# Attention with row-tiled heads, its maximum subtracted in PSUM, in a one-layer transformer tower on one Trainium2 core

## The chip, the cores and the metric

The kernel runs on one NeuronCore of a Trainium2 chip, as one program. The metric is device time in microseconds, from launch to the end of the core. Three runs of the kernel before took 438.0, 438.5 and 439.53 us, a median of 438.5. One core has five engines that run side by side and wait for each other by semaphores: TensorE (PE), VectorE (DVE), ScalarE (ACT), GpSimd (POOL) and SyncE (SP), the last for DMA.

## The reference

The input is 16 sequences of 128 token ids; the model width is 128. Everything is fp32. Cut to what matters here:

```python
h = embed_and_layernorm(ids)                        # (16, 128, 128)
# attention block, applied to a layer norm of h, with a residual
Q, K, V = proj(W_q), proj(W_k), proj(W_v)           # 8 heads of 16
scores = einsum('bhtd,bhsd->bhts', Q, K) / sqrt(16)
attn = softmax(scores, axis=-1)                     # with the row maximum subtracted
ctx = einsum('bhts,bhsd->bhtd', attn, V)
y = ctx.reshape(B, T, D) @ W_o.T + x
h1 = layernorm(y) (and the tower's residual)
# hierarchical mixture of experts on a layer norm of h1
c1: top 2 of 8 groups; c2: top 2 of 8 experts in each group; softmax weights
out = sum over groups and experts of c1 * c2 * (relu(x @ W1 + b1) @ W2 + b2)
```

Each token thus goes to 4 of 64 experts.

## The kernel before

It has three stages on the time line. First the embedding: ids are turned into one-hot rows, and all 16 sequences are embedded and normed into `h`. Then attention, sequence by sequence, and beside it, for groups of CH=4 sequences (a chunk, c), the layer norm after attention, the router and the dispatch of each token's row to four rows of a DRAM table by indirect DMAs. Last the experts: 128 tiles of 128 rows, each transposed, multiplied by its expert's two matrices and scattered back, and the sum of four picks. The order of the work is written by hand, one program for each engine; there is no scheduler. Semaphores tell one engine how far another is.

Attention for a sequence b: `x_transpose` and `qkv` (PE) make the transposed queries and keys of all 8 heads as one 128x128 block each, ahead by two sequences. GpSimd's `keys` multiplies the key block by a mask for each head, so that the product with the full query block gives one head's scores; two products of 512 columns (`scores`) fill the banks S0 and S1. DVE's `maxima` takes the negated row maximum of each head, ACT's `exps` does eight exponentials with that maximum as bias, `probs_transpose` turns the eight blocks keys-first, `probsT_copy` copies them out of PSUM, and `context` multiplies them by the values in four column strips. `context_back` turns the result, `normed_context` (DVE) divides by the sum, `context_out` and `out_proj` bring it through W_o, and `residual` (DVE) adds the input.

The post-processing of chunk c-1 is spread over the four sequences j=0..3 of chunk c in DVE's `chunk`: j=0 `attention_moments` and `hidden`, j=1 `hidden_moments` and `hidden_inv_std`, j=2 `first_picks`, j=3 `second_picks`, `pair_weights`, `first_rows` and `placing`. On ACT j=2 has `hidden_normed` and `xfT_copy`, on PE j=2 `router_rows` and `router_logits`, j=3 `router_ranks`. In PE's `chunk` of before, `out_proj(b-1)` stands right behind `context(b)`. GpSimd's `dispatch(c)` issues 16 indirect DMAs for a chunk and reads one buffer, `payload`, which ACT (`payloads`) and DVE (`placing`) may fill again only when the chunk before has been dispatched.

## Time and profile before

| | |
|---|---|
| median of 3 runs (range) | 438.5 us (438.0 to 439.53) |
| span of the profiled execution | 437.1 us; the page gives no time beyond it |
| busy: PE / DVE / ACT / POOL | 285.1 / 301.5 / 185.4 / 253.7 us |
| busy, share of the span | 65% / 69% / 42% / 58% |
| chain that ended last | PE 28%, DVE 21%, issue 14%, POOL 13%, SP's queue 10%, DMA 7%, ACT 5% |
| mean granted TensorE clock | 0.820 of full speed |

A span is the time from the first to the last instruction. The granted clock is TensorE's, as a share of full speed; it has two levels, 1.0 (2.4 GHz) and 0.5 (1.2 GHz), and a stretch shows their mean. In a row of the time line the columns are: start, length (both us), engine, line of the kernel, operation, what it writes and from what, and how often it stands there in a run; in brackets how long the engine was idle before and what ended that. PE shows two records for one fp32 matmul and one for a transpose; PEld is its weight load. `stage_area` holds all buffers of a stage. The line numbers are those of the listing above.

### The profile page before, as it was taken

To read this page: it belongs to the slowest core of one execution; us is meant where nothing else is said; L and a number is where in the kernel's file an instruction comes from. 1 tells how busy PE (TensorE), PEld (TensorE's weight loads), DVE (VectorE), ACT (ScalarE), POOL (GpSimd) and SP (SyncE) were. 2 spreads that over 40 slices of the span, in tenths; PEclk is the share of its full clock that TensorE was granted. 3 is DMA by queue.
4 is the path that set the end of the run, shared out by engine and by line. 5 is a ranking of instruction groups with operands and counts; after the bars stand their busy time and mean duration, and the time that the engine had idled before them with its cause. 6 is when DMAs were issued, how large, how long until landed. Compare 5 with 4: busy or idle time off the path is not lost.

```text
span 437.1 us, 8925 instructions
## 1 busy us (share of the span) xinstructions
PE 285.1 (65%) x1995; PEld 228.9 (52%) x1996; DVE 301.5 (69%) x999; ACT 185.4 (42%) x567; POOL 253.7 (58%) x310
## 2 busy tenths in 40 slices
PE   2626879696759667513100597989999999989700
PEld 1523545454436443402000586979889898878500
DVE  4998854969895889794820375768778787666227
ACT  2002677664656474422200254546556565543100
POOL 6003323322487748887577276777777777777700
PEclk9976899896896796655555699999999999999555
DMA  3899990000001000101144455555333333221076
GB/s 56 216 349 353 348 300 3 0 2 1 0 31 43 24 8 26 51 25 56 37 129 121 96 137 118 138 130 131 89 91 81 89 90 92 73 50 31 3 246 234
DMA packets 57940, 44.79 MB, mean 102 GB/s; under 512 B 9068, under 2 KB 53704, under 8 KB 57912
## 3 DMA queue, kind: packets, MB, share of 16 engines
q1 hardware_dynamic: 48504, 34.33, 28.3%
q0 software_dynamic: 6144, 8.56, 6.3%
q10 hardware_dynamic: 3264, 1.59, 1.3%
q8 instruction: 10, 0.16, 0.2%
q14 instruction: 18, 0.15, 0.1%
HBM read 30.46 MB, written 18.16 MB: 111 GB/s over the span
## 4 chain that ended last, share of the span: by engine, by line
PE 28%; DVE 21%; issue 14%; POOL 13%; SPq 10%; DMA 7%; ACT 5%; POOLq 0%; ACTq 0%; DVEq 0%
PE M L724 8%; POOL dispatched_rows L474 7%; PE PT L714 5%; PE M L714 4%; SPq L324 4%; SPq L318 3%; POOL expert_outputs L515 3%; PE S L580 3%; PE S L707 3%; DMA experts<-expert_outputs 2%; POOL stage_area L426 2%; ACT stage_area L799 2%; DMA expert_outputs<-stage_area 2%; DMA stage_area<-dispatched_rows 1%; DVE h L1101 1%
## 5 line engine op out<-in xcount | busy, mean ns | idle before, releaser
L515 POOL DMA_INDIRECT expert_outputs<-stage_area x128 | 125.8, 983 | 47.6 <-issue 29.7
L946 ACT ACTIVATE stage_area<-PT,stage_area 128x128 f32<-128x128 f32 x128 | 46.9, 367 | 78.5 <-PE PT L714 78.1
L724 PE MATMUL M<-experts,stage_area 128*128 x512 | 79.0, 277 | 0.4
L426 POOL TENSOR_TENSOR stage_area<-stage_area,head_mask 128x512 f32<-128x512 f32 x32 | 34.2, 1089 | 73.7 <-ACT stage_area L790 73.7
L474 POOL DMA_INDIRECT dispatched_rows<-payload,pick_row x64 | 63.2, 988 | 22.1 <-issue 18.6
L724 PEld LDWEIGHTS M<-experts,stage_area 128*128 128x128 f32 x512 | 67.6, 192 | 1.1 <-issue 1.1
L707 PE MATMUL S<-ident,stage_area 128*128 128x128 f32 x128 | 37.3, 291 | 34.8 <-DMA stage_area<-dispatched_rows 29.3
L1410 DVE TENSOR_SCALAR stage_area<-M,stage_area 128x128 f32<-128x128 f32 x128 | 44.9, 351 | 21.7 <-PE M L724 18.8
L1399 DVE COPY stage_area<-S 128x128 f32<-128x128 f32 x128 | 36.1, 282 | 33.5 <-PE S L707 33.3
L939 ACT COPY stage_area<-experts 128x258 f32 x128 | 50.7, 398 | 19.7 <-issue 12.7
L714 PE MATMUL PT<-stage_area 128*128 128x128 f32 x256 | 53.5, 291 | 0.0
L714 PE MATMUL M<-stage_area 128*128 128x128 f32 x256 | 51.8, 284 | 0.0
L1403 DVE TENSOR_SCALAR stage_area<-M,stage_area 128x128 f32<-128x128 f32 x128 | 44.9, 351 | 9.3 <-PE M L714 7.6
L580 PE MATMUL S<-stage_area 128*128 128x512 f32 x64 | 40.2, 762 | 4.0 <-POOL stage_area L426 2.5
L714 PEld LDWEIGHTS PT<-stage_area 128*128 128x128 f32 x256 | 40.8, 199 | 0.9
L714 PEld LDWEIGHTS M<-stage_area 128*128 128x128 f32 x256 | 40.9, 199 | 0.0
L707 PEld LDWEIGHTS S<-ident,stage_area 128*128 128x128 f32 x128 | 18.3, 143 | 40.8 <-issue 26.0
L799 ACT ACTIVATE stage_area<-S,stage_area 128x128 f32<-128x128 f32 x128 | 36.9, 389 | 4.9 <-DVE stage_area L1162 4.9
L589 PE MATMUL PT<-ident,stage_area 128*128 128x128 f32 x128 | 24.4, 333 | 7.8 <-ACT stage_area L799 7.6
L1162 DVE TENSOR_REDUCE stage_area<-S 128x4 f32<-128x512 f32 x32 | 21.1, 685 | 10.0 <-PE S L580 9.5
L589 PEld LDWEIGHTS PT<-ident,stage_area 128*128 128x128 f32 x128 | 18.2, 172 | 11.0 <-ACT stage_area L799 10.9
L580 PEld LDWEIGHTS S<-stage_area 128*128 128x128 f32 x64 | 14.4, 251 | 16.6 <-issue 12.7
(205 smaller groups left out, 463.5 us busy)
## 6 DMA issues: line engine op xcount, KB each, us to landing
experts<-in_L_ffn_W_dram SPq DMA_DIRECT2D x16, 1024.0 KB, 12.0
stage_area<-dispatched_rows SPq DMA_DIRECT2D x128, 66.0 KB
experts<-expert_outputs SPq DMA_DIRECT2D x4, 1024.0 KB, 9.0
dispatched_rows<-pad_rows SPq DMA_DIRECT2D x57, 66.0 KB, 2.5
expert_outputs<-stage_area POOLq DMA_INDIRECT x128, 2.2
dispatched_rows<-payload,pick_row POOLq DMA_INDIRECT x64, 2.3
out_dram<-h ACTq DMA_DIRECT2D x4, 256.0 KB, 3.2
dispatched_rows<-pad_rows ACTq DMA_DIRECT2D x8, 66.0 KB, 3.5
```

Of the source, the lines that this page charges most:

```text
L426: nc.gpsimd.tensor_tensor(k_heads[:, j % 2, 4 * k:4 * k + 4, :], qkT[:, j % 2, 1:2, :].broadcast_to([P, 4, P]), head_mask[:, 4 * k:4 * k + ...
L474: nc.gpsimd.indirect_dma_start(x_rows, bass.IndirectOffsetOnAxis(ap=pick_row[:, q, j:j + 1], axis=0), payload[:, q, j, :], None).then_inc( ...
L515: nc.gpsimd.indirect_dma_start(y_rows, bass.IndirectOffsetOnAxis(ap=x_t[:, r, D:D + 1].bitcast(U32), axis=0), y_t[:, r, :], None, bounds_c ...
L580: nc.tensor.matmul(S[k][:, :], qkT[:, j % 2, 0, :], k_heads[:, j % 2, 4 * k:4 * k + 4, :].rearrange("p h s -> p (h s)"), start=True, stop= ...
L707: nc.tensor.transpose(x_bank[r % 2][:, 0:128], x_t[:, r, 0:D], ident[:]).then_inc(s("xT_t_ps"), 1)
L714: nc.tensor.matmul(h_bank[k][r % 2][:, 0:128], w1[:, k, :], xT_t[:, r % 2, :], start=True, stop=True).then_inc(s(f"h_ps{k}"), 1)
L724: ins = nc.tensor.matmul(y_bank[r % 2][:, 0:128], hT_t[:, r % 2, k, :], w2[:, k, :], start=(k == 0), stop=(k == FC - 1))
L799: ins = nc.scalar.activation(probs[:, j % 2, 4 * k + i, :], S[k][:, 128 * i:128 * i + 128], ACT.Exp, bias=neg_max[:, j % 2, 4 * k + i:4 * ...
L939: nc.scalar.copy(w_now[:, r % W_BUFS, :], experts[:, bass.ds(e, 1), 0:FF + FC].squeeze(1)).then_inc(s("w1_now"), 1)
L946: nc.scalar.activation(hT_t[:, r % 2, 0, :], h_bank[0][r % 2][:, 0:128], ACT.Relu, bias=w_now[:, r % W_BUFS, FF:FF + 1]).then_inc(s("hT0"), 1)
L1403: V.tensor_scalar(hT_t[:, r % 2, 1, :], h_bank[1][r % 2][:, 0:128], w_now[:, r % W_BUFS, FF + 1:FF + 2], 0.0, ALU.add, ALU.max).then_inc(s ...
L1410: V.tensor_scalar(y_t[:, r, :], y_bank[r % 2][:, 0:128], x_t[:, r, D + 1:D + 2], None, ALU.mult).then_inc(s(f"y_tile{r % 2}"), 1)
```

## The change

The head masks, GpSimd's `keys` and the transposes of probabilities go. The query and key weights are laid out so that head i of four sits in its own strip of 32 partitions (16 used, 16 zero), and the eight heads are two groups g of four strips. Queries and keys are formed for a pair of sequences (256 columns), each in two products. The scores of a head are then a product with 32 contracted rows in strip i, into bank i of a PSUM tensor of four banks: eight products for the maxima. DVE reduces them; the negated maxima are turned on PE (`max_turned`) and copied (`max_copy`). Then the scores are formed a second time with keys as rows (`scores_turned`), and a second product, of a selecting matrix `pick_max` and the turned maxima, adds the negated maximum in PSUM. ACT does the exponential of two banks at once, straight into the layout that `context` reads. The loops are written out; the input ring is 6 deep; `yn` is gone and the hidden state is written to `h` directly; beta and dispatch follow one another on GpSimd. `out_proj`, `router_logits` and `xfT_copy` stand elsewhere in their engines' order.

```diff
@@ gpsimd
+            for i in range(HQ):
+                for g in range(HB):
+                    nc.gpsimd.affine_select(out=pick_max[:, g, :], in_=pick_max[:, g, :], compare_op=ALU.not_equal,
+                                            fill=1.0, base=-(32 * i + g), pattern=[[0, P]], channel_multiplier=1
+                                            ).then_inc(s("max_set"), 1)
...
-            keys(0, 0)
-            keys(1, 1)
-            with pool.Fori(0, NCH - 2) as c:
-                for j in range(CH):
-                    keys(c * CH + j + 2, j)
...
+            for c in range(NCH):
+                add_picked(c)
+                if c + 2 < NCH:
+                    add_beta(c + 2)
+                if c < NCH - 1:
+                    combine_weights(c)
+                dispatch(c, rows)
@@ tensor
+            def scores_for_max(b):
+                pe.wait_ge(s("kT"), b // 2 + 1)
+                for half in range(2):
+
+                    ge(pe, "probs", 2 * b - 1 + half)
+                    for g in range(HB):
+                        for i in (2 * half, 2 * half + 1):
+                            ins = nc.tensor.matmul(scores[:, i, 128 * g:128 * g + 128], head(qT, b, i, g),
+                                                   head(kT, b, i, g), start=True, stop=True)
+                    ins.then_inc(s("scores"), 1)
...
+            def scores_turned(b):
+                pe.wait_ge(s("nmT"), b + 1)
+                for half in range(2):
+                    pair = (2 * half, 2 * half + 1)
+                    for g in range(HB):
+                        for i in pair:
+                            nc.tensor.matmul(scores[:, i, 256 + 128 * g:384 + 128 * g], head(kT, b, i, g),
+                                             head(qT, b, i, g), start=True, stop=False)
+                        for i in pair:
+                            ins = nc.tensor.matmul(scores[:, i, 256 + 128 * g:384 + 128 * g],
+                                                   pick_max[32 * i:32 * i + 32, g, :],
+                                                   nmT[32 * i:32 * i + 32, b % 2, :], start=False, stop=True)
+                    ins.then_inc(s("scoresT"), 1)
...
+            def batch(b):
+                c, j = b // CH, b % CH
+                more = b + 1 < B
+                if more:
+                    scores_for_max(b + 1)
+                if b > 0:
+                    context_out(b - 1)
+                context(b)
+                if more:
+                    max_turned(b + 1, b)
+                if c > 0 and j == 2:
+                    router_rows(c - 1)
+                context_back(b)
+                if b % 2 == 0 and b + 2 < B:
+                    pair_queries(b // 2 + 1)
+                if b % 2 == 1 and more:
+                    pair_values(b // 2 + 1)
+                if b > 0:
+                    out_proj(b - 1)
+                if more:
+                    scores_turned(b + 1)
+                if b % 2 == 0 and b + 2 < B:
+                    pair_keys(b // 2 + 1)
+                if b % 2 == 1 and b + 3 < B:
+                    pair_turned(b // 2 + 2)
+                if c > 0 and j == 2:
+                    router_logits(c - 1)
+                if c > 0 and j == 3:
+                    router_ranks(c - 1)
@@ scalar
+            def exps(b):
+                for half in range(2):
+                    act.wait_ge(s("scoresT"), 2 * b + half + 1)
+                    nc.scalar.activation(probsT[:, b % 2, 2 * half:2 * half + 2, :, :].rearrange("p i g t -> p i (g t)"),
+                                         scores[:, 2 * half:2 * half + 2, 256:512], ACT.Exp).then_inc(s("probs"), 1)
@@ vector
             def residual(b, j):
 
-                ge(dve, "y_norm", b - CH + 1)
+                ge(dve, "h1_here", b // CH)
                 dve.wait_ge(s("o_ps"), b + 1)
-                V.tensor_tensor(y[:, j, :], M0[:, 256:384], xa[:, j, :], ALU.add).then_inc(s("y"), 1)
+                V.tensor_tensor(y[:, j, :], OB[:, 256:384], xa[:, b % XA_RING, :], ALU.add).then_inc(s("y"), 1)
```

The order of DVE's steps in a sequence is as before. What moves stands on PE and ACT, most of all in the third sequence of a chunk (j=2). On PE before, in that sequence (M are the banks M0 to M3, S those of the scores; L615 `context_out`, L601 `context`, L619 `out_proj`, L627 `router_rows`, L569 to L571 `qkv`, L608 `context_back`, L634 `router_logits`; rows of register work lie between where lines are left out):

```order
L615 MATMUL M<-ident,stage_area 128x128
L601 MATMUL M<-stage_area 32x128 x8
L619 MATMUL M<-w_T,stage_area 128x128
...
L627 MATMUL M<-ident,xf 128x128
L569 MATMUL M<-stage_area,w_T 128x128
L570 MATMUL M<-stage_area,w_T 128x128
L571 MATMUL M<-w_T,stage_area 128x128
L608 MATMUL M<-ident,stage_area 128x128 x2
L634 MATMUL M<-g,xfT 128x72 x4
```

And now (`turned` and `context` are banks; L591 `max_turned`, L644 `router_rows`, L622 `context_back`, L554 `pair_queries`, L636 `out_proj`, L599 and L602 the second forming with its subtraction):

```order
L630 MATMUL turned<-ident,stage_area 128x128
L614 MATMUL context<-stage_area 32x128 x8
L591 MATMUL turned<-ident,stage_area 128x128
L644 MATMUL routed<-ident,xf 128x128 x4
L622 MATMUL context<-ident,stage_area 128x128 x2
L554 MATMUL projected<-stage_area,w_qk 128x256 x2
L636 MATMUL turned<-w_T,stage_area 128x128
L599 MATMUL scores<-stage_area 128x128 x2
L602 MATMUL scores<-stage_area,pick_max 128x128 x2
```

The output projection moved from right behind the context to behind the transposes of the maxima and the queries; three more such pairs of rows of the second forming and the keys follow before `router_logits`, which before came two transposes after `qkv`. On ACT before, in the same sequence (L840 `hidden_normed`, L799 `exps`, L815 `context_copy`, L790 and L793 `qkv_copy`, L845 `xfT_copy`):

```order
L840 ACTIVATE xf<-yn,shift,rstd 128x128 x4
L799 ACTIVATE stage_area<-S,stage_area 128x128 x4
L815 COPY stage_area<-M 128x256
L790 COPY stage_area<-M 128x256
L793 COPY stage_area<-M 128x8x16
L845 COPY xfT<-M 128x512
L799 ACTIVATE stage_area<-S,stage_area 128x128 x4
```

And now (L834 `max_copy`, L867 `hidden_normed`, L819 `queries_copy`, L839 `exps`, L872 `xfT_copy`):

```order
L846 COPY stage_area<-context 128x256
L834 COPY stage_area<-turned 128x128
L867 ACTIVATE xf<-h,shift,rstd 128x128 x4
L819 COPY stage_area<-projected 128x512
L839 ACTIVATE stage_area<-scores 128x512 x2
L872 COPY xfT<-routed 128x512
```

The four normings stand behind the copy of the maxima, and the copy for the router behind both exponentials, where it stood between them.

## Rows read from the trace of the kernel before

**Rows 1.** Busy time by stretch: stretch, length, busy (instructions), granted clock, DMA share, GB/s.

```profile
56.00:73.46 17.46, 13.84 (x101) 8.96 (x100) 7.23 (x20) 13.71 (x47) 7.33 (x7) 1.00 0.51 162
73.46:110.44 36.98, 28.16 (x202) 18.30 (x203) 30.81 (x101) 22.13 (x73) 9.61 (x9) 0.86 0.00 1
110.44:154.09 43.65, 31.51 (x194) 20.34 (x189) 34.62 (x102) 23.88 (x77) 30.58 (x36) 0.77 0.07 25
154.09:191.21 37.12, 22.97 (x153) 14.28 (x145) 32.60 (x100) 19.06 (x58) 27.97 (x39) 0.72 0.09 30
191.21:219.32 28.11, 4.61 (x27) 3.39 (x27) 20.30 (x85) 6.51 (x14) 19.46 (x25) 0.50 0.12 39
219.32:240.70 21.38, 1.01 (x4) 0.34 (x4) 2.53 (x14) 1.02 (x3) 16.78 (x19) 0.50 0.47 127
```

The five busy times of a row are those of PE, PEld, DVE, ACT and POOL.

**Rows 2.** Time line, DVE, the maxima of sequences 5 to 8.

```profile
73.46 0.69 DVE L1162 TENSOR_REDUCE stage_area<-S 128x4 f32<-128x512 f32 x1 [2.58 <-PE S L580]
...
82.77 1.28 DVE L1162 TENSOR_REDUCE stage_area<-S 128x4 f32<-128x512 f32 x2
...
90.31 1.29 DVE L1162 TENSOR_REDUCE stage_area<-S 128x4 f32<-128x512 f32 x2
...
98.85 1.29 DVE L1162 TENSOR_REDUCE stage_area<-S 128x4 f32<-128x512 f32 x2
```

**Rows 3.** Time line, one POOL product and small DVE operations beside POOL's work.

```profile
76.53 2.04 POOL L426 TENSOR_TENSOR stage_area<-stage_area,head_mask 128x512 f32<-128x512 f32 x2 [4.15 <-ACT stage_area L790]
76.57 1.02 DVE L997 SCALAR_TENSOR_TENSOR nt_b<-nt_b 128x4 f32<-128x4 f32 x1
...
87.41 0.16 DVE L997 SCALAR_TENSOR_TENSOR nt_b<-nt_b 128x4 f32<-128x4 f32 x1
...
102.73 0.92 DVE L1261 TENSOR_TENSOR w_pair<-top 128x36 f32<-128x36 f32 x1
...
122.84 4.09 DVE L998 SCALAR_TENSOR_TENSOR var<-nt_s,nt_b 128x4 f32<-128x4 f32 x1
```

**Rows 4.** Time line, DVE, the residual in j0 and j1 of the first such chunk.

```profile
75.49 0.29 DVE L1180 TENSOR_TENSOR y<-M,stage_area 128x128 f32<-128x128 f32 x1 [0.48 <-PE M L619]
...
83.97 0.28 DVE L1180 TENSOR_TENSOR y<-M,stage_area 128x128 f32<-128x128 f32 x1
```

**Rows 5.** Time line, PE: scores (512 columns), context in column strips, output projection.

```profile
72.30 1.98 PE L580 MATMUL S<-stage_area 128*128 128x512 f32 x4
...
74.32 0.64 PE L601 MATMUL M<-stage_area 128*32 128x128 f32 x16
...
74.89 0.49 PE L619 MATMUL M<-w_T,stage_area 128*128 128x128 f32 x2
```

**Rows 6.** Time line, ACT: exponentials, copies of 512 and 128 columns, normings.

```profile
74.58 1.15 ACT L799 ACTIVATE stage_area<-S,stage_area 128x128 f32<-128x128 f32 x4
...
77.91 1.10 ACT L808 COPY stage_area<-PT 128x512 f32<-128x512 f32 x2
...
78.89 0.28 ACT L786 COPY stage_area<-M 128x128 f32<-128x128 f32 x1
...
90.41 1.65 ACT L840 ACTIVATE xf<-yn,shift,rstd 128x128 f32<-128x128 f32 x4
```

**Rows 7.** Time line, the router's logits on PE and DVE's first pick.

```profile
94.40 1.08 PE L634 MATMUL M<-g,xfT 128*128 128x72 f32 x8 [0.58 <-ACT xfT L845]
...
95.58 0.46 DVE L1236 TENSOR_REDUCE top<-M 128x36 f32<-128x288 f32 x1 [1.19 <-PE M L634]
```

**Rows 8.** Time line, PE, eight transposes at half clock and at full.

```profile
85.21 2.33 PE L589 MATMUL PT<-ident,stage_area 128*128 128x128 f32 x8
...
95.32 1.04 PE L589 MATMUL PT<-ident,stage_area 128*128 128x128 f32 x8
```

**Rows 9.** Chain of waits: first and last of its 15 dispatches of the last chunk.

```profile
219.32 0.98 POOL dispatched_rows L474
...
237.15 0.97 POOL dispatched_rows L474
```

512 lines of the change are left out of this document (235 added, 277 removed).

## The prediction

> **What bounds the kernel now.** I read the chain of waits first: through the attention stage it hops between PE, ACT, DVE and POOL, so no engine alone is full there; after that it is dispatch (from 219.32 us [rows 9]), then the expert tiles. The busy time by stretch [rows 1] gives the stages. In each row the reader is to compare DVE's busy time with the length. Sequences 0 to 3 have nothing but attention, and DVE is busy 7.2 of 17.5 us: a loop of latencies. The next three stretches also carry, on DVE, the layer norm and routing of the four sequences before; it is busy 30.8 of 37.0, 34.6 of 43.7 and 32.6 of 37.1 us. There DVE paces the loop. After them come the last chunk's routing (28.1 us, nearly all one DVE chain) and its dispatch; both and the expert stage keep their instructions, so what the change is worth is the time from 56.0 to 191.2 us.
>
> The starts of the maxima [rows 2] cut the first post-processing chunk (sequences 4 to 7) into four intervals, the last ending at 110.44 [rows 1]: 9.31, 7.54, 8.54 and 11.59 us, 36.98 in all. I call them j0 to j3, and M the start of the maxima in each.
>
> Part of them is DVE held up while POOL works on SBUF. A tiny operation of 0.16 us takes 1.02 us when it begins just after POOL's head-mask product did, and one took 4.09 us while POOL went from its keys into the combine weights [rows 3]. In this chunk five operations are stretched, the first and the last of them in the rows, by 0.86 to 0.72 us, 4.0 in all, and 0.6 us are small ones and a gap: 4.6 us.
>
> **Removed.** The key products on POOL: two of about 1.0 us a sequence, and with them the stretching, 4.6 us in this chunk. Eight transposes of probabilities a sequence and their two ACT copies (1.10 us), four small exponentials a half instead of one wide one: eight at 1.15 us for four [rows 6] become two of 512 elements, which the copies of that size in rows 6 put at about 0.6 us each. ACT drops from 3.4 to 1.2 us a sequence here. ACT is not the bound in the chunks, so this counts only in the latency below.
>
> **Added on PE.** An fp32 product is two records. Four records of 512 columns take 1.98 us and two of 128 columns 0.49 [rows 5]; with a for 512 columns and c for the end of the last, 4a+c = 1.98 and a/2+c = 0.49, so a is 0.43 and c 0.28. A 128x512 score product is then 0.86 us, a 128x128 one 0.22, and 0.2 to 0.3 pass until the last result stands. The new kernel has 8 products with 32 contracted rows for the maxima and 16 more, keys first, for the exponentials. If two row strips run side by side, the maxima's 4 products of a half take 0.43+0.2 us and the 8 of the second forming take 0.85+0.2 us, the other half 0.85 later at most. If all run one behind another, 0.86+0.2 and 1.7+0.2. For side by side speak the column-strip products [rows 5]: eight in 0.64 us, where 8 times 0.22 would be 1.76. They are no proof, since their weights have 32 columns. I take side by side and keep the other as a rival.
>
> **The loop of latencies (sequences 1 to 3).** From the maxima's start M, warm: both reductions 1.3; their transpose 1.35 to 1.62; its copy on ACT 0.28 [rows 6], to 2.0; meanwhile PE turns the context back (two transposes, 0.22) and in an even sequence forms queries for a pair (two products of 256 columns, 0.43 each), in an odd one values (0.44), then the output projection 0.22. So the second forming starts at 2.75 (even) or 2.3 (odd), its first half is exponentiated 1.7 later; in an even sequence the pair's keys (0.86) stand ahead of the next scores. Next maxima: even 2.75+1.7+0.86+0.7 = 6.0, odd 2.3+1.7+0.3+0.75, the 0.3 for two input norms ahead of the exponentials on ACT: 5.05, and with hand-overs 6.1 and 5.25. Two odd and one even: 16.6 us against 17.46 [rows 1]. Gain 0.9. That the scores are formed from one copy of the banks keeps the loop serial, as before.
>
> **The chunks with post-processing.** Here the order counts (the pieces of order above).
> - Residual. DVE's residual of the sequence before now waits for an output projection that stands behind this sequence's maxima, their transpose and the query or value products. Before, it started at M+2.03 in j0 and M+1.20 in j1 [rows 4]. Now: projection out at 2.75+0.25 = 3.05 (j0), 2.6 (j1). All of DVE's post-processing is queued behind it: +1.0 and +1.4.
> - Router, j2. ACT's copy of the maxima is ahead of the four normings (1.65 us [rows 6]), which end at M+3.6; row transposes to 3.95; context, queries, projection to 5.2; second forming 5.2 to 6.9, exponentials to 7.6, and only behind these the copy of the transposed rows (512 columns again, 0.6) to 8.2; logits 8.3 to 9.4, eight records in 1.08 us [rows 7]. In the trace the first pick began at 95.58, which is M+5.27 [rows 2, 7]. DVE's next maxima are queued behind the picks: +4.1, less 0.2 of stretching counted above.
> - j3. Second picks go first, so residual costs nothing. But POOL now adds picked rows, adds beta and makes the combine weights in one go just while DVE places rows. The bounds are nothing and the 4.09 us of rows 3; I take 2.0.
> - Payload copies, two and two, stand beside PE's work; the dispatch of a chunk (16 at 1.27 us: the 15 on the chain begin over 17.83 us [rows 9]; with the landing some 23 us) starts 3 us into the second sequence of a chunk and must end before the placing of the fourth writes, 29 us on: not late at this pace.
>
> Warm sum for a chunk: 36.98-4.6+1.0+1.4+3.9+2.0 = 40.7 us.
>
> **The clock.** The granted clock was 0.86, 0.77 and 0.72 in the three stretches [rows 1], a mix of full speed and half: eight transposes took 1.04 us at full and 2.33 us (with a pause in them) at half [rows 8]. While DVE finishes an interval PE stands still, as it had before the slow transposes, so I let half of the new PE path run at half clock. Cold costs 1.6 (j0), 1.2 (j1) and 2.2 (j2); half of it is 2.5 a chunk: 43.2. The last chunk has no pair ahead in j2 (-1.7) and no maxima in its last sequence (-1.3): 40.2.
>
> **Sum.** 2 x 43.2 + 40.2 = 126.6, against 36.98+43.65+37.12 = 117.75: +8.9. Less 0.9 from the first sequences: +8.0. Prologue: products for a pair instead of one sequence before the first scores, and more memory sets on POOL. DVE still has the norms of the other twelve sequences to finish between the first and the second maxima, and covers both; if that cover were short, at most +1.7. Tail: nothing. 437.1+8.0 = 445.1 us of span. The profiled execution's page gives no time beyond its span; the median of the runs, 438.5, lies 1.4 above, which I carry over: 446.5.
>
> The Trainium skill ("TensorE: Matmul & The Clock Gate", Part 3) says that matmuls in different row groups run concurrently and gives 3.07x for four strips, but for moving operands of 512 columns; in Part 2 it adds that a 32x128 weight load takes as long as a 128x128 one. Here N is 128. By the first rule the sum stands as it is; by the second the rival below holds.
>
> **Rivals.**
> 1. *Weight loads run one behind another.* The logits products move only 72 columns, yet their eight records take 1.08 us [rows 7], (1.08-0.28)/7 = 0.11 us apart, where 72/512 of 0.43 would be 0.06: there the load of 128 weight columns sets the pace. If row strips share one path for loads, 16 and 32 records at 0.107 make 1.7 and 3.4 us. The first sequences' intervals become 7.2, 8.3, 7.2 = 22.7 (+6.1 on the sum above), and j2 grows by 1.7 warm, 3.4 cold: about +2.7 in each of three. 446.5+14.2 = 461.
> 2. *DVE's relief decides (faster).* If the residual and the logits come no later than before (PE and ACT ahead, a warm clock), a chunk loses its stretching and gets POOL's 2 us: 34.4, 35 and some 33 us; the middle one cannot be under about 35, since dispatch holds the placing (3+23 us from the second sequence, and j0 before it). 102 to 105 in place of 117.75, with the 0.9: 438.5-14 = 425. It decides from the point where the added waits of a chunk (6.3 us warm) fall below what the trace's stretching costs, 4.6 in the first chunk and more in the second, which is 6.7 us longer. Half of it gives 432. For it speaks DVE's high busy share; against it the fixed order on PE and ACT.
> 3. *Both cancel.* Warm throughout: 40.7x2+37.7 = 119.1, +1.4-0.9: 439.
>
> **Chances.** Forecast 0.46 (own range 441 to 453); rival 1 0.20; rival 2 0.26; rival 3 0.08. The measurement tells about 0.3% (1.3 us) from no change. Rival 2 is faster; rival 3 I split, 0.06 same and 0.02 slower. Faster 0.26, same 0.06, slower 0.68. The range cuts the outer half of rival 2 and of rival 1: 429 to 462.
>
> **What would show it.** The residual's idle time waiting for the output projection, 1 us or more in even sequences; DVE idle before the first pick 2.5 us or more, released by the logits; starts of the maxima in the first chunk 10, 8, 13, 12 apart; no DVE operation of 4 us in the second sequence of a chunk; eight row-strip products for the maxima in about 0.65 us a half and not above 1.1. I am wrong if the intervals of a chunk sum to under 37 us, or if the first sequences' intervals are 7 us and more.

## The result, and the profile after

The changed kernel takes 459.1 us (median; 456.3 to 460.8) beside 438.6 us (438.0 to 439.5) for the kernel before on the same chip: a ratio of 1.045, 95% interval 1.039 to 1.051. It is slower by 20.5 us. Forecast were 446.5 us and +8.0. The sign held, and so did the whole range of 429 to 462 us; the forecast's own range of 441 to 453 us and its size did not. Executions of one kernel can differ by some per cent together with the granted clock; where they fall into groups, the ratio is that of the faster group.

The profiled execution spans 458.8 us against 437.1, 21.7 more. The page of the changed kernel, its busy times, and the granted clock in 40 slices of 11.5 us, in tenths of full speed:

```profile
span 458.8 us, 9686 instructions
PE 304.8 (66%) x2587; PEld 261.0 (57%) x2588; DVE 283.1 (62%) x999; ACT 160.9 (35%) x435; POOL 223.6 (49%) x286
PEclk9965569959587557855555559999999999999655
```

DVE, ACT and POOL all have less to do than before (301.5, 185.4 and 253.7 us); only PE has more (285.1). By busy time alone this reads as an even trade. The stretches say where the time went. They answer to [rows 1]: the second interval (M1 to M2), the next three, the three chunks, the last chunk's routing. Columns: stretch, length, busy time of PE, PEld, DVE, ACT, POOL with instructions, granted clock, DMA share, GB/s.

```profile
50.20:61.19 10.99, 10.08 (x78) 7.31 (x76) 4.36 (x22) 3.01 (x6) 0.00 (x0) 0.50 1.09 347
61.19:80.39 19.20, 17.75 (x228) 13.89 (x230) 6.82 (x18) 10.18 (x25) 1.27 (x1) 0.90 0.16 50
80.39:123.49 43.10, 32.15 (x359) 24.67 (x355) 28.50 (x102) 16.36 (x40) 6.03 (x12) 0.76 0.00 1
123.49:172.32 48.83, 36.30 (x334) 29.18 (x334) 28.68 (x103) 17.42 (x42) 21.68 (x28) 0.64 0.07 23
172.32:214.02 41.70, 24.94 (x239) 19.52 (x239) 26.25 (x102) 14.33 (x33) 20.50 (x27) 0.66 0.08 27
214.02:241.00 26.98, 4.61 (x27) 3.39 (x27) 19.17 (x85) 4.64 (x10) 17.41 (x21) 0.50 0.12 40
```

The second interval of the kernel before, at full clock:

```profile
48.79:56.02 7.23, 5.92 (x59) 3.89 (x59) 5.38 (x22) 4.66 (x16) 2.07 (x2) 1.00 1.10 348
```

In the first chunk DVE was busy 30.8 of 37.0 us before and is busy 28.5 of 43.1 now: it waits. The three chunks take 43.1, 48.8 and 41.7 us against 37.0, 43.7 and 37.1. The others: the second maxima start at 50.20 (48.79 before, +1.4), the second interval takes 10.99 (7.23, +3.8), the next three 19.20 (17.44, +1.8); the last chunk's routing gives 1.1 back.

The time line of the changed kernel in the third sequence of the first chunk (its maxima at 96.52) shows both waits that were forecast. Start, duration, engine, line, in brackets the idle time before and who ended it:

```profile
98.53 1.65 ACT L867 ACTIVATE xf<-h,shift,rstd 128x128 f32<-128x128 f32 x4
100.92 1.80 PE L554 MATMUL projected<-stage_area,w_qk 128*128 128x256 f32 x4
102.56 0.39 PE L636 MATMUL turned<-w_T,stage_area 128*128 128x128 f32 x2
103.05 0.29 DVE L1210 TENSOR_TENSOR y<-turned,stage_area 128x128 f32<-128x128 f32 x1 [5.25 <-PE turned L636]
104.52 1.13 PE L561 MATMUL projected<-stage_area,w_qk 128*128 128x256 f32 x4
105.13 0.58 ACT L872 COPY xfT<-routed 128x512 f32<-128x512 f32 x1
105.86 1.08 PE L651 MATMUL routed<-g,xfT 128*128 128x72 f32 x8 [0.20 <-ACT xfT L872]
106.87 0.74 PE L583 MATMUL scores<-stage_area 32*128 32x128 f32 x16
107.05 0.46 DVE L1264 TENSOR_REDUCE top<-routed 128x36 f32<-128x288 f32 x1 [2.95 <-PE routed L651]
```

The residual (L1210) waits 5.25 us for the output projection (L636) behind the pair's queries (L554); the first pick waits 2.95 us for logits (L651) that stand behind the second forming and the pair's keys (L561). All eight row-strip products of the maxima (L583, 16 records) take 0.74 us: faster than the 0.65 us that was forecast for each half of them.

### The profile page after: what moved, and what is told of

Same layout as the page of the kernel before. It is cut to its first block, busy times and chain, and to the rows that moved or that the text cites. A ratio compares the mean times of both kernels' runs of the same rounds, so it can differ in the third digit from the quotient of the medians.

```text
span 458.8 us, 9686 instructions
## 1 busy us (share of the span) xinstructions
PE 304.8 (66%) x2587; PEld 261.0 (57%) x2588; DVE 283.1 (62%) x999; ACT 160.9 (35%) x435; POOL 223.6 (49%) x286
## 3 DMA queue, kind: packets, MB, share of 16 engines
q10 hardware_dynamic: 3264, 1.59, 1.3%
## 4 chain that ended last, share of the span: by engine, by line
PE 40%; DVE 26%; issue 11%; SPq 8%; POOL 6%; DMA 5%; ACT 2%; POOLq 0%; ACTq 0%; DVEq 0%
PE scores L737 4%; PE routed L747 4%; DVE stage_area L1191 4%; PE context L747 4%; POOL dispatched_rows L473 3%; SPq L327 3%; PE scores L599 3%; PE projected L554 3%; POOL expert_outputs L499 3%; PE scores L730 2%; SPq L321 2%; DVE h L1466 2%; PE scores L602 2%; PE turned L737 2%; PE projected L737 2%
## 5 line engine op out<-in xcount | busy, mean ns | idle before, releaser
L973 ACT ACTIVATE stage_area<-scores,stage_area 128x128 f32<-128x128 f32 x128 | 47.0, 367 | 77.4 <-PE scores L737 77.0
L730 PE MATMUL scores<-ident,stage_area 128*128 128x128 f32 x128 | 37.1, 290 | 34.7 <-DMA stage_area<-dispatched_rows 26.7
L1421 DVE COPY stage_area<-scores 128x128 f32<-128x128 f32 x128 | 36.1, 282 | 33.8 <-PE scores L730 32.8
L737 PE MATMUL scores<-stage_area 128*128 128x128 f32 x256 | 53.5, 291 | 0.1
L737 PEld LDWEIGHTS scores<-stage_area 128*128 128x128 f32 x256 | 41.1, 200 | 0.8 <-issue 0.2
L747 PE MATMUL routed<-experts,stage_area 128*128 x256 | 39.9, 279 | 0.6 <-issue 0.3
L747 PE MATMUL context<-experts,stage_area 128*128 x256 | 39.6, 278 | 0.0
L747 PEld LDWEIGHTS routed<-experts,stage_area 128*128 128x128 f32 x256 | 34.1, 193 | 1.3 <-issue 1.3
L747 PEld LDWEIGHTS context<-experts,stage_area 128*128 128x128 f32 x256 | 34.0, 194 | 0.2 <-issue 0.2
L1191 DVE TENSOR_REDUCE stage_area<-scores 128x4 f32<-128x512 f32 x32 | 20.5, 683 | 14.5 <-PE scores L583 14.5
L1432 DVE TENSOR_SCALAR stage_area<-context,stage_area 128x128 f32<-128x128 f32 x64 | 22.4, 351 | 10.8 <-PE context L747 10.2
L599 PE MATMUL scores<-stage_area 32*128 32x128 f32 x256 | 28.6, 371 | 0.4 <-ACT stage_area L834 0.4
L602 PE MATMUL scores<-stage_area,pick_max 32*128 32x128 f32 x256 | 26.6, 340 | 0.0
L839 ACT ACTIVATE stage_area<-scores 128x512 f32<-128x512 f32 x32 | 18.7, 597 | 21.3 <-PE scores L602 21.3
```

The source lines that it names most:

```text
L599: nc.tensor.matmul(scores[:, i, 256 + 128 * g:384 + 128 * g], head(kT, b, i, g), head(qT, b, i, g), start=True, stop=False)
L602: ins = nc.tensor.matmul(scores[:, i, 256 + 128 * g:384 + 128 * g], pick_max[32 * i:32 * i + 32, g, :], nmT[32 * i:32 * i + 32, b % 2, :], ...
L730: nc.tensor.transpose(x_bank[r % 2][:, 0:128], x_t[:, r, 0:D], ident[:]).then_inc(s("xT_t_ps"), 1)
L737: nc.tensor.matmul(h_bank[k][r % 2][:, 0:128], w1[:, k, :], xT_t[:, r % 2, :], start=True, stop=True).then_inc(s(f"h_ps{k}"), 1)
L747: ins = nc.tensor.matmul(y_bank[r % 2][:, 0:128], hT_t[:, r % 2, k, :], w2[:, k, :], start=(k == 0), stop=(k == FC - 1))
L973: nc.scalar.activation(hT_t[:, r % 2, 0, :], h_bank[0][r % 2][:, 0:128], ACT.Relu, bias=w_now[:, r % W_BUFS, FF:FF + 1]).then_inc(s("hT0"), 1)
```

## The experiments

Each names its intervals by the starts of the maxima, M: the first to fourth interval of a chunk are j0 to j3 of the forecast. All times are medians; the kernel before took 439.1 to 439.6 us beside them. A number such as 1.030 is the ratio to that kernel, with its 95% interval. "Warm" is at full clock, "cold" at half. Intervals and waits are read from one profiled execution of each kernel.

**Three orders, one at a time.** *x_resid* moves two calls on DVE:

```diff
+ if c > 0 and j == 1: hidden_moments(c - 1)
+ normed_context(b)
  if b > 0:
      residual(b - 1, (j - 1) % CH)
      residual_stats(b - 1, (j - 1) % CH)
  if c > 0 and j == 0: attention_moments(c - 1)
- if c > 0 and j == 1: hidden_moments(c - 1)
- normed_context(b)
```

> Edit of the changed kernel: VectorE does the normalised context (and in the second sequence of a chunk the hidden moments) first and the residual behind them; nothing else moves. Theory A (VectorE stands idle because the residual waits for an output projection that is late in TensorE's order): in the changed kernel this idle time is 33.2 us over 15 residuals, of which the attention loop needs only part on its path; behind the context the residual should wait under 1 us each, and the first two intervals of each of three chunks shorten by 1 to 1.5 us each: 6 to 8 us less, 451 to 453 us. Rival B (the loop is paced by TensorE's own work at half clock, keys first scores 3.1 us and pair products 2 us, and VectorE's waits only fill its slack): 458 to 460 us, the idle time turns up before the maxima instead.

452.3 us, 1.030 (1.025 to 1.035): 6.8 less. At full clock the second interval of a chunk falls from 7.6 to 5.9 us (chunk 2), and the residual there waits for nothing:

```profile
132.85 0.21 DVE L1199 RECIPROCAL stage_area<-context 128x8 f32<-128x8 f32 x1
133.31 0.28 DVE L1210 TENSOR_TENSOR y<-turned,stage_area 128x128 f32<-128x128 f32 x1
135.88 1.28 DVE L1191 TENSOR_REDUCE stage_area<-scores 128x4 f32<-128x512 f32 x2
```

Theory A holds in time and for the second intervals. The first ones gave only 0.4 to 0.8 us, and residuals there still wait up to 1.7 us for the projection, in third intervals up to 1.3. Of the 8.7 us between the two profiles, 3.7 lie ahead of the chunks, most of it in a stretch whose length varies with the clock (below).

*x_router* moves, in the third sequence, ACT's four norms ahead of the copy of the maxima, its copy of the turned rows ahead of the exponentials, and on PE:

```diff
  out_proj(b - 1)
+ router_logits(c - 1)
  scores_turned(b + 1)
  pair_keys(b // 2 + 1)
- router_logits(c - 1)
```

> Edit of the changed kernel, third sequence of a chunk only: ScalarE does the four hidden norms before its copy of the turned maxima, its copy of the turned rows stands ahead of the exponentials, and TensorE forms the router logits ahead of the second forming of the scores. Theory A (logits come late because they stand behind the second forming, the pair's keys and the exponentials): VectorE's idle time before its first pick, 2.95, 5.59 and 5.19 us, falls under 1 us, the third interval drops from 13.5 and 16.3 us by 3 to 4.5 us each and the last chunk by about as much: 9 to 12 us less, 447 to 450 us. Rival B (TensorE's work at half clock paces the interval): the norms (1.65 us) and logits (1.1 us warm, 1.8 cold) now stand ahead of the second forming and lengthen the path by 2 to 3.5 us, which eats the gain: 457 to 460 us.

Its executions fall into two groups, four from 437.5 to 443.0 us and six from 448.3 to 450.9, with clocks of 0.80 to 0.84 and 0.77 to 0.78; the profiled one is of the second. The ratio of the first group is 1.001 (0.997 to 1.005), some 20 us back, more than theory A had; the second group is 10 us below the changed kernel, as theory A had it. In the profiled one the chunks take 40.8, 44.0 and 37.3 us, and the third intervals 11.5 and 11.8 us, not 13.5 and 16.3; the first pick no longer waits, but starts right behind the residual, which is now the late one:

```profile
144.65 0.29 DVE L1210 TENSOR_TENSOR y<-turned,stage_area 128x128 f32<-128x128 f32 x1 [5.41 <-PE turned L636]
145.62 0.46 DVE L1264 TENSOR_REDUCE top<-routed 128x36 f32<-128x288 f32 x1
```

*x_shift* does each of a pair's four steps (turned inputs, queries, keys, values) one place earlier, so that keys stand where queries stood (ACT's copies move with them; here only PE's order, shortened):

```diff
- b even: pair_queries | scores_turned | pair_keys
- b odd:  pair_values  | scores_turned | pair_turned
+ b even: pair_keys    | scores_turned | pair_values
+ b odd:  pair_turned  | scores_turned | pair_queries
```

> Edit of the changed kernel: the four steps for a pair of sequences (turned inputs, queries, keys, values) are each done one place earlier, so that in an even sequence keys stand where queries stood and values where keys stood, in an odd one the turned inputs where values stood and queries where the turned inputs stood. The copy of the keys on ScalarE no longer stands between the exponentials and the next scores. Theory A (the next scores wait for that copy, idle 3.4 us over the kernel, and for the key products, 1.1 us warm and 2.1 us at half clock, ahead of it): the even intervals shorten by 0.7 warm to 1.5 us cold, 7 of them, and the odd ones by about 0.3: 6 to 12 us less, 447 to 453 us. Rival B: the same products stand on TensorE all the same, the queries of an odd sequence now take the place of the keys, and what an even interval gains an odd one loses: 457 to 461 us.

460.3 us, 1.048 (1.043 to 1.053): no gain. At full clock the intervals become 6.0 and 6.0 us where they were 7.35 and 5.3. The even one had really waited for keys and their copy, which the forecast left out:

```profile
72.54 1.13 PE L561 MATMUL projected<-stage_area,w_qk 128*128 128x256 f32 x4
73.70 0.59 ACT L823 COPY stage_area<-projected 128x512 f32<-128x512 f32 x1 [0.45 <-PE projected L561]
74.34 0.74 PE L583 MATMUL scores<-stage_area 32*128 32x128 f32 x16 [0.68 <-ACT stage_area L823]
```

(This time line is of the changed kernel.) But a pair gains only 0.65 us, and the second pair's queries now delay the second maxima by 2.6 us (52.77 for 50.20). Rival B's time holds.

**Both orders at once** (*y_resid_router*).

> Both orders at once: the residual behind the normalised context, and the router's norms, rows and logits ahead of the second forming. Theory A (two separate places at which VectorE's queue waits for something late in the order of TensorE and ScalarE): the gains add, 6 to 7 us for the residual and 10 to 20 for the router, 436 to 443 us, chunks of about 40, 42 and 36 us. Rival B (the loop of latencies and TensorE's clock are next at once): what one edit gives the other no longer can, 446 to 451 us.

441.8 us, with executions from 430.4 to 447.3 us, too far apart for a ratio. Profiled at 441.2: chunks of 35.7, 40.8 and 37.4 us. The median lies in theory A's range, but with this spread that shows little. The gains add in the first chunk, where the clock was 1.00 in the first three intervals; in the second and third chunk it was 0.50 in the first interval, which took 11.4 us against 8.3 in the first chunk.

**GpSimd's block in the fourth interval.** The block is what GpSimd does in one go beside the placing: picked rows, beta, combine weights. *x_pool* issues the whole dispatch ahead of it:

```diff
+ dispatch(c, rows)   # all chunks but the last
  add_picked(c); add_beta(c + 2); combine_weights(c)
- dispatch(c, rows)   # stays there in the last chunk
```

> Edit of the changed kernel: in the first three chunks GpSimd issues the 16 dispatch transfers before it adds the picked rows, adds beta and makes the combine weights; in the last chunk the order stays. Theory A (the block of GpSimd work stretches VectorE's placing: 1.49 and 1.17 us for products that take 0.41 alone, 2.0 us in all in the fourth interval): the three fourth sequences lose about 1.5 us each, 3 to 4.5 us less, 454 to 456 us, and the 1.49-us product falls to about 0.45. Rival B (the fourth interval is set by late picks and ranks, and what is moved stretches other VectorE work in the next chunk as much): 458 to 460 us.

484.9 us, 1.106 (1.099 to 1.112): 26 us more, which neither theory had. The fourth intervals fall to 12.3 and 12.3 us from 13.5 and 14.6, but the next first pick must not overwrite what the combine weights read, and they stand behind 16 transfers:

```profile
158.78 0.46 DVE L1267 TENSOR_REDUCE top<-routed 128x36 f32<-128x288 f32 x1 [13.77 <-POOL combine L465]
```

*y_plus_pool*, on top of both orders, puts only six transfers ahead.

> As the run with both orders, and GpSimd issues the first six of the 16 dispatch transfers of a chunk before it adds beta and makes the combine weights, the other ten behind them, so that this work no longer stands beside VectorE's placing, and is still done long before the next first pick. Theory C (stretching by GpSimd in the fourth interval, about 2 us a chunk as forecast; with the whole dispatch ahead the two fourth intervals were 12.3 us in place of 13.5 and 14.6): 1 to 2 us less in each of two chunks, 2 to 4 us below the run with both orders. Rival: the block moves beside the next chunk's residuals and moments and stretches those as much: no difference beyond 1.5 us.

442.1 us, 1.005 (1.001 to 1.010) of the kernel before: no measurable difference from the run without it. Profiled, the fourth interval fell by 1.4 and 0.6 us, but the third interval of chunk 2 rose from 9.9 to 12.5, since the first pick now waits 4.5 us for the combine weights (below). *x_interleave* cuts the block into single operations with a transfer between each two, in the changed kernel alone.

> The changed kernel with GpSimd's beta and combine weights cut into single operations with one dispatch transfer between each two, behind the first two transfers of the chunk. Theory C (an unbroken run of GpSimd operations holds VectorE's neighbouring operation for as long as the run lasts, 1 to 3 us; single ones hold it 0.6 us at most): the fourth interval falls from 13.5 and 14.6 by 1 to 2 us and no VectorE operation of the next interval takes over 1.5 us: 3 to 5 us less, 454 to 456 us. Rival: the transfers wait for the payload copies (13.4 and 13.8 us in the changed kernel), so the pieces land beside the second and third sequence of the next chunk, where the first pick waits for the combine weights: 458 us or more.

460.0 us, 1.043 (1.038 to 1.049), executions 457 to 466: the rival holds. Its profile is of the longest execution. There the fourth intervals are 12.4 us both, as with the block gone; but the transfers waited 17.8 us for ACT's payload copies, and the pieces landed where the next sequences need them (second interval of chunk 2: 10.8 us, one 0.17-us operation taking 1.91).

What the block costs where it meets DVE is best seen in two kernels with both orders. Between the same operations, without POOL beside them (*y_plus_fill*):

```profile
120.24 1.14 DVE L1246 SCALAR_TENSOR_TENSOR h<-y,rstd,h 128x128 f32<-128x128 f32 x4
```

and with POOL's beta and combine weights beside them (*z_best*):

```profile
117.94 4.26 DVE L1242 SCALAR_TENSOR_TENSOR h<-y,rstd,h 128x128 f32<-128x128 f32 x4
118.38 1.00 POOL L473 DMA_INDIRECT dispatched_rows<-payload,pick_row  x1 [0.30 <-issue]
119.40 1.28 POOL L436 TENSOR_TENSOR h<-h,bet_a 128x512 f32<-128x512 f32 x1
120.62 0.64 POOL L458 TENSOR_TENSOR combine<-oh,w_pair 128x256 f32<-128x256 f32 x1
```

The same four operations take 3.1 us longer, and one of them has nearly all of it. All 16 operations of this line in *z_best*, as shortest, median and longest in ns:

```profile
L1242 DVE SCALAR_TENSOR_TENSOR h<-y,rstd,h x16: 338/347/3472, 83.9 to 192.3; 128x128 f32<-128x128 f32 x16
```

The one of 3.47 us is longer than any single GpSimd operation beside it (1.28 us). The Trainium skill ("SBUF — State Buffer", section "SBUF: two separate sides") says that a VectorE operation with two SBUF inputs and a GpSimd one that reads SBUF share a port pair, that whichever starts first holds it for the whole instruction and that the other blocks. The rows agree in kind; in length they do not, since the wait lasted over several GpSimd operations, and the measurement decides.

**The kernel before, with its keys off GpSimd** (*b_no_keys*): `k_heads[:, j % 2, 4*k:4*k+4, :]` becomes `[..., 0:8]`, so that nearly all of the masked keys are left out.

> The kernel before, with GpSimd's masked keys cut from 4x128 to 4x8 elements a piece from the third sequence on (the rest of the masked keys is stale: this part of the computation is left out), all waits kept. It prices what the change removes from GpSimd by itself. Theory R (the stretching of VectorE's work by GpSimd's keys, 4.6 us in the first chunk and more in the second, is on the path, as the forecast's sum took it): 10 to 14 us less, 425 to 429 us. Rival S (VectorE's queue waits as often for others in the old order, and the shorter operations only lengthen its idle time): at most 4 us less, 435 to 438 us. The 4.09-us operation in the second chunk should be gone in both.

425.0 us, 0.967 (0.962 to 0.972): 14 us less. Theory R holds. The three chunks:

```profile
72.55:105.49 32.94, 26.22 (x206) 17.06 (x204) 26.55 (x102) 22.30 (x73) 2.97 (x9) 0.95 0.00 1
105.49:141.14 35.65, 26.37 (x169) 17.27 (x170) 28.88 (x101) 23.17 (x74) 23.64 (x36) 0.86 0.09 30
141.14:176.91 35.77, 21.80 (x159) 14.35 (x157) 29.43 (x100) 20.41 (x60) 25.83 (x41) 0.78 0.10 32
```

They are 4.0, 8.0 and 1.4 us shorter than in the kernel before [rows 1]. So the keys off GpSimd are worth 14 us by themselves, and the rest of the change costs some 34.

**The clock.** *x_fill* gives PE products of the identity with itself while it would wait for the maxima:

```diff
  context(b)
+ if more and b > CH:
+     for _ in range((14, 2, 2, 8)[j]):
+         nc.tensor.matmul(PB[:, 384:512], ident[:], ident[:], start=True, stop=True)
  max_turned(b + 1, b)
```

> The changed kernel with nothing but products of the identity with itself on TensorE while it waits for the next maxima, in sequences 5 to 14: 14, 2, 2 and 8 by place in the chunk. They compute nothing that is used. Theory D (part of the excess of the last two chunks is half clock behind VectorE's post-processing): the intervals behind the fourth place fall from 10.3 and 10.0 to about 8.3 us, those of the third place by 1 to 3 us, 452 to 455 us in all. Rival: those intervals are set by VectorE's queue, 458 to 461 us.

450.8 us, 1.026 (1.021 to 1.031): 8.3 less, more than expected, but not where. First two stretches of the changed kernel (first and third interval of chunk 2):

```profile
123.49:133.81 10.32, 8.24 (x78) 6.56 (x78) 6.34 (x32) 3.90 (x9) 0.00 (x0) 0.70 0.01 2
141.41:157.71 16.30, 13.68 (x90) 10.74 (x90) 5.00 (x13) 5.29 (x12) 12.26 (x13) 0.56 0.16 53
```

and the same two with the products, then the whole of chunk 2 (48.83 us at 0.64 without them):

```profile
117.84:128.17 10.33, 7.96 (x82) 6.18 (x82) 6.36 (x32) 4.28 (x9) 0.00 (x0) 0.83 0.01 2
135.77:149.52 13.75, 11.28 (x104) 8.89 (x105) 5.01 (x14) 5.23 (x12) 10.40 (x12) 0.88 0.16 53
117.84:161.67 43.83, 34.16 (x386) 27.59 (x386) 28.58 (x104) 17.32 (x42) 21.66 (x28) 0.92 0.08 26
```

The first interval did not move; the third gave 2.5 us and the fourth 2.5 (14.6 to 12.2). Chunk 1 fell from 43.1 to 41.7 us, chunk 2 from 48.8 to 43.8 and chunk 3 not at all (41.9), where the products hardly raised the clock (0.66 to 0.68). In this pair of profiles 4.3 us more lie ahead of the chunks, where both kernels are the same: the second interval took 8.0 in place of 11.0. That stretch has the same instructions in several kernels here and took 7.4 to 11.0 us, at clocks of 0.84 down to 0.50.

*y_plus_fill* adds the products to both orders and the six transfers, here in the first chunk too.

> As the run with the six transfers ahead, and TensorE multiplies the identity by itself into an unused quarter of the projection's bank while it would wait for the next maxima: 14, 2, 2 and 8 products of 128 columns in the first to fourth sequence of the later chunks (in a kernel that has none there, TensorE waits 5.4 us in the first and 2.9 to 6.6 us in the fourth). They compute nothing that is used. Theory D (half clock behind these waits lengthens the loop, 2 to 3 us an interval): the granted clock of the chunks rises from about 0.7 to 0.85 or more and the time falls by 4 to 8 us. Rival: at half clock 14 products take about 6 us instead of 3.1, TensorE comes late to the maxima, and the time rises by 2 to 5 us.

441.7 us, 1.005 (1.002 to 1.008): no gain in time, though the clock of the whole span rose to 0.84 and the first intervals of chunks 2 and 3 fell from 9.5 and 11.4 to 8.1 us at a clock of 1.00. Chunk 3 took 37.2 us at 0.84, where it had taken 40.6 at 0.58. What ate it: the 14 products also stood in the first chunk, where PE has no wait, 11.0 us in place of 8.3. And with six transfers ahead of the combine weights, these came late too. In its time line DVE's first pick waits for them, GpSimd waits for ACT's payload copies, which the program does two and two in the sequences behind, then DVE waits for a transfer to land:

```profile
136.79 0.46 DVE L1269 TENSOR_REDUCE top<-routed 128x36 f32<-128x288 f32 x1 [4.48 <-POOL combine L465]
162.61 0.98 POOL L473 DMA_INDIRECT dispatched_rows<-payload,pick_row  x1 [11.74 <-ACT payload L886]
188.68 0.25 DVE L1339 TENSOR_TENSOR payload<-pick_vals,w_pair 128x8 f32<-128x8 f32 x2 [2.50 <-DMA dispatched_rows<-payload,pick_row]
218.82 1.02 POOL L473 DMA_INDIRECT dispatched_rows<-payload,pick_row  x1 [2.41 <-ACT payload L886]
```

*x_warm* puts 40 such products into PE's wait of some 9.5 us ahead of the first pair (`for _ in range(40): nc.tensor.matmul(scores[:, 3, 256:384], ident[:], ident[:], ...)`), *b_warm* does so in the kernel before.

> The changed kernel with 40 products of the identity with itself on TensorE in the 9.3 us in which it waits between the embedding and the first pair of sequences. They compute nothing that is used. Theory D (half clock after that idle time is what made the first intervals long): the first pair's queries and keys take 1.03 and 1.13 us in place of 2.08 and 2.07, the first maxima start 2 us earlier, the second interval takes 6.5 to 8 us in place of 11 and the fifth maxima start at about 71 in place of 75: 4 to 6 us less, 453 to 455 us. Rival: VectorE's norms of the other twelve sequences take over as the bound of this stretch, 457 to 460 us.

> The kernel before with the same 40 identity products between the embedding and the first sequence. It tells whether the half clock at the start costs the kernel before anything: there TensorE's work ahead of the first maxima is less, and the granted clock was back at 1.0 by 50 us. Theory D for it: 0 to 2 us less, 437 to 439 us. If the clock were no cause: 439 to 440 us.

459.7 us, 1.044 (1.040 to 1.048), and 439.7 us, 0.999 (0.997 to 1.001): no gain in either. In x_warm the second maxima do start 3.1 us earlier (47.10), then the second interval takes 10.9 us and chunk 1 45.5. The granted clock is the third figure from the end of each row:

```profile
20.00:34.00 14.00, 14.00 (x110) 13.66 (x109) 13.15 (x70) 0.16 (x1) 1.32 (x3) 1.00 1.09 351
34.00:42.00 8.00, 4.42 (x32) 2.80 (x31) 7.71 (x33) 3.41 (x8) 1.27 (x1) 1.00 1.09 349
42.00:44.00 2.00, 1.59 (x28) 1.62 (x30) 2.00 (x9) 0.66 (x2) 0.00 (x0) 0.86 1.09 358
44.00:45.00 1.00, 1.00 (x9) 0.64 (x6) 0.97 (x5) 0.52 (x2) 0.00 (x0) 0.50 1.08 356
45.00:58.02 13.02, 11.50 (x94) 8.41 (x92) 6.42 (x33) 3.66 (x8) 0.00 (x0) 0.50 1.09 349
```

It fell to half just before 44 us, with PE busy 1.59 of those 2 us, and stayed there for 13 us in which PE was busy 11.5. The cold stretch had moved, not gone. For this place theory D's gain does not come.

**The price of PE's own work.** *x_nosub* leaves out `matmul(scores, pick_max, nmT)`, the subtraction of the maxima.

> The changed kernel without the eight products a sequence that subtract the maxima inside PSUM (this part of the computation is left out); maxima, their transpose, its copy and all waits stay. It prices half of the second forming. By the forecast's sum (eight products of 128 columns with 0.22 us a pair of strips) it is 0.85 us a sequence on the path at full clock, 1.7 at half, 16 sequences: 13 to 18 us less if it is all on the path, 441 to 446 us. If VectorE's queue and the order on TensorE set the chunks, only the first five sequences give it back: 452 to 455 us.

450.5 us, 1.023 (1.017 to 1.029): 8.6 less, between the two. Warm intervals 4.9, 6.4 and 4.9 against 5.3, 7.35 and 5.3: 0.4 to 0.95 us a sequence on the path, not 0.85 throughout. Chunks 1 and 3 gave only 0.35 us each. Chunk 2 gave 4.5 (48.8 to 44.3), at a clock of 0.69 for 0.64; how much of that is the clock is open.

*x_strip0* has `return t[0:32, ...]` for every head, so that all scores are taken from the first strip.

> The changed kernel with all score products taken from the first strip of 32 partitions (heads 0 and 1 stand for all eight: this part of the computation is changed), the same number, shapes and order of products. Nothing can then run beside another strip's product. If row strips run side by side in the changed kernel, the maxima's 16 records go from 0.74 to about 1.7 us and the 32 of the second forming from 1.7 to about 3.4 us at full clock, which is 2.7 us a sequence warm and 5 us cold where it is on the path: 475 to 500 us. If the weight loads were the pace in any case (0.107 us a record), no difference: 457 to 461 us.

564.5 us, 1.286 (1.280 to 1.292), far more than expected. The 16 records of the maxima in the changed kernel at half clock, and with one strip at half clock:

```profile
59.91 1.25 PE L583 MATMUL scores<-stage_area 32*128 32x128 f32 x16 [0.68 <-ACT stage_area L823]
```

```profile
99.88 3.78 PE L583 MATMUL scores<-stage_area 32*128 32x128 f32 x16 [0.67 <-ACT stage_area L823]
```

Three times as long: in the changed kernel the strips run side by side. This kernel's clock was 0.68 on the whole, which adds to the time.

**A version just under the kernel before.** *z_best* joins both orders, six transfers ahead, the products without those of the first chunk, and all four payload copies at the end of the sequence that places the chunk:

```diff
- if c > 1 and j == 0: payloads(c - 2, range(0, 2))
- if c > 1 and j == 1: payloads(c - 2, range(2, CH))
  if c > 0 and j == 3:
      gaps(c - 1)
+     payloads(c - 1, range(CH))
```

> The changed kernel with the residual behind the normalised context, the router's part ahead of the second forming, six of 16 dispatch transfers ahead of beta and the combine weights, the identity products on TensorE only from the fifth sequence's successor on (14, 2, 2, 8), and the four payload copies of a chunk on ScalarE at the end of the sequence that places it, not two and two in the next two sequences. In the run with the six transfers and the products GpSimd waited 11.7 us for these copies before the second chunk's dispatch, VectorE then 2.5 us for its landing and the last dispatch started 2.3 us behind that of its placing. Theory E (the dispatch chain is the bound that took over once the attention loop was shorter): dispatches of the first chunks start 10 us or more earlier, the last one at about 213 us in place of 218.8, and with 2.7 us less in the first chunk's first interval the time is 431 to 435 us, under the kernel before. Rival: the copies delay ScalarE's next exponentials or the span keeps its end through the last chunk's routing: 438 to 441 us.

437.2 us, 0.995 (0.992 to 0.998): 2 us under the kernel before, 22 under the changed one, and between the two ranges that were expected. The last chunk's dispatch starts at 216.62 us (218.82 in y_plus_fill, 219.32 in the kernel before [rows 9]), not at 213.

```profile
76.68:110.84 34.16, 30.66 (x402) 24.90 (x399) 26.46 (x102) 18.07 (x44) 1.22 (x4) 1.00 0.01 2
110.84:151.43 40.59, 34.20 (x389) 28.46 (x388) 29.80 (x104) 17.58 (x42) 21.37 (x28) 0.87 0.09 28
151.43:187.45 36.02, 25.22 (x259) 20.54 (x257) 27.94 (x101) 12.14 (x29) 21.28 (x28) 0.77 0.09 31
```

The first chunk at full clock takes 34.2 us, 2.7 less than with the products in it: that covers the 2.2 us by which the dispatch is earlier. Moving the copies ended GpSimd's 11.7-us wait and the pick's 4.5, but GpSimd's block then met DVE's work: chunk 2 has the 3.47-us operation shown above and takes 1.9 us more than in y_plus_fill, chunk 3 1.1 less. So the copies' move shows no gain of its own. *z_warm* adds the pieces of x_interleave and the 40 products.

> The best version so far (437.2 us) with the pieces of the combine weights between the transfers and the 40 products ahead of the first pair. If both act as in theory C and D: the first interval of the third chunk falls from 11.3 to 8.3 us and its 4.26-us operation to under 1.5, the start gains 2 to 4 us: 430 to 433 us. If the last chunk's routing and dispatch keep the end: 435 to 438 us.

437.7 us, 0.993 (0.990 to 0.996): no measurable difference from z_best. The second maxima start 3.4 us earlier, and at the sixth 0.3 us are left of it; the first intervals of chunks 2 and 3 stay at 10.8 and 10.5 us.

## Why the prediction was right or wrong

**Excess, by place.** Over the forecast of +8.0 the span grew 13.7 us more: 1.4 in the prologue, 3.8 in the second interval, 2.6 in the next three, -0.1, 5.6 and 1.5 in the chunks, -1.1 at the end. The direction was right. Three terms were not: the prologue and second interval, put at nothing; the even one of the first intervals, without ACT's copy of the keys; and the half-clock share of the second chunk.

**Prologue "covered by DVE":** the step that failed first. Between the first and second maxima the cover was nearly there; the 1.4 us ahead of the second maxima was allowed as a bound of 1.7 and summed as nothing. The next interval is paced by PE at half clock, 10.1 of 11.0 us busy, with DVE at 4.4. In nine other profiles of the same instructions it took 7.4 to 9.0 us eight times and 11.0 once, so the cost beyond the 7.2 of before is 0.2 to 3.8 us, by where the clock returns.

**First intervals, 16.6 us for three:** the odd ones right (5.3 for 5.25), the even one wrong: 7.35 for 6.1, above the 7 us that the forecast itself named as a sign of being wrong. The step gave the pair's keys 0.86 us and forgot ACT's copy behind them; keys and copy are 1.13 and 0.59, with the hand-overs. At full clock this is 1.3 us, the rest of 2.6 is half clock.

**"Half of it is cold", 2.5 us a chunk:** the largest failure. A clock of 0.76 in chunk 1, a mix of 1.0 and 0.5, is half clock for about half of the time, as the forecast had it; the 0.64 of chunk 2 is half clock for 72% of it. Chunk 2 took 5.6 us more than the forecast; with the identity products, at 0.92, it took 43.8, 0.6 above the forecast. So 5.0 of its 48.8 us went with the clock, in the third and fourth interval. The 3.1 us that stay above the warm sum of 40.7 are not traced. PE waits for DVE at the end of the fourth interval, and behind that wait the new chain of PE and ACT starts at half speed, where the forecast mixed half and half:

```profile
124.82 0.47 PE L591 MATMUL turned<-ident,stage_area 128*128 128x128 f32 x1 [5.41 <-DVE stage_area L1191]
```

Chunk 3 took 1.5 us more than the forecast, 1.2 of it above the first chunk's in its first interval (9.96 us at 0.74, 8.73 at 1.00). The identity products left that interval at 9.96, but with both orders it took 11.4 us at 0.50, and 8.1 at 1.00 with the products beside them. Half clock is thus the likely cause, not a shown one.

**Chunk 1, 43.1 for 43.2:** luck in part. The maxima were to start 10, 8, 13 and 12 us apart and did so 8.7, 7.4, 13.5 and 13.5 apart; two short and two long intervals cancel.

**Row strips side by side:** right. Records 0.74 us at full clock, 1.25 at half; one strip takes three times that. The time came out at rival 1's 461, but not by its mechanism.

**Removed from GpSimd, 4.6 us a chunk:** about right for the first chunk (4.0 measured alone). For the others it was mis-sized: measured alone it is 8.0 in the second, where setting that chunk level with the first took away 4.6 and the 6.7 by which it was longer, 11.3 in all, and 1.4 in the third. The 4.09-us operation of [rows 3] is gone. The change moves other work of GpSimd too, which these figures do not price.

**Residual, +1.0 and +1.4:** right in place, at M+3.2 and M+2.7 in the first chunk for 3.05 and 2.6. Taking the wait away gave 1.3 to 1.7 us in warm second intervals and only 0.4 to 0.8 in first ones.

**Router in the third sequence, +3.9:** right in place and about right in size: 2.0 and 4.5 us in two third intervals, with 2.3 to 4.8 us in the chunk.

**GpSimd's block in the fourth, +2.0:** about right in size (0.6 to 2.3 with the block or part of it elsewhere). That it can't simply go elsewhere was not seen.

**Rival 2** rested on the relief of DVE, which b_no_keys prices at 14 us, close to its 14; but the waits that it needed to be small were there.

Not settled: why the same program takes one of several clock patterns, which spreads one kernel (x_router) over 13 us; what keeps chunk 2 above the warm sum; and the third chunk's last 1.5 us.

## What to carry to other kernels

Price what a change removes and what it adds apart: here the removal alone was worth 14 us, and the rest cost some 34, of which the best version won back 22. When products become the waiting chain, write down for each consumer what stands ahead of its producer on both engines, copies included; moving the residual and the router's steps gave back 17 us (459.1 to 441.8), leaving out eight products a sequence 8.6. Expect a new bound behind each one removed (projection, logits, combine weights, payload copies, clock). Forecast half clock as a range for each stretch, not as one share for all: it was 48% of the time in one chunk and 72% in the next. And do not let one chunk stand for the others when their rows differ by 6.7 us.

## What the runs showed of the hardware

- Two row strips of 32 partitions, used in turn, give 16 fp32 records of 128 columns in 0.74 us at full clock and 1.25 at half; from one strip the same 16 take 3.78 us at half.
- At full clock PE was busy 14.0 of 14.0 us, then 4.4 of 8.0 with no pause over 0.9 us, and 1.6 of 2.0; in the last it fell to half, and it stayed there through 13.0 us with 11.5 busy. In z_best it stayed at 1.00 over the 11.28 us of chunk 2's first interval with 7.83 busy. So the busy share of a stretch does not by itself tell its clock. The Trainium skill ("TensorE: Matmul & The Clock Gate", Part 1) describes half rate as the default that work releases. The rows agree behind DVE's long waits (0.70 in the interval behind the wait of 5.4 us) and differ in those 13.0 us; the measurement decides.
- Beside a run of GpSimd operations, none longer than 1.28 us, one VectorE operation took 3.47 us in place of 0.35.
